# Where the extra piece of a quad stands in two attention loops

## The diff under test

In the first attention (`rope` false) the extra piece goes from the end of step 0 to the end of step 1, in the second (`rope` true) to the end of step 2. In the second, VectorE's two exchanges go from step 2 to step 3 of their quads, and the addition of the residual from step 3 to step 1 of quad r = 1. GpSimd's `lay_values` goes from before the scaling, the split of the maxima and the regrouping to behind them. Everything is computed as before.

```diff
-    beside_of = {(0, 0): "n", (1, 0): "q", (2, 0): "k", (3, 0): "v"}
+    BESIDE = 2 if rope else 1
+    beside_of = {(0, BESIDE): "n", (1, BESIDE): "q", (2, BESIDE): "k", (3, BESIDE): "v"}
...
-                if r == 3 and b < B:
-                    lay_values(b)
                 if by_tokens and i >= 1:
                     scale_sums(i - 1)
                 if i + 2 < QUADS:
                     split_max(i + 2)
                 if by_tokens and i + RING < QUADS:
                     regroup(i + RING)
+                if r == 3 and b < B:
+                    lay_values(b)
...
-                    if b < B and (i % TPB, k) == (0, 0):
+                    if b < B and (i % TPB, k) == (0, BESIDE):
                         turn_tokens(b)
-                    if b < B and (i % TPB, k) == (1, 0):
+                    if b < B and (i % TPB, k) == (1, BESIDE):
                         queries(b)
-                    if b < B and (i % TPB, k) == (2, 0):
+                    if b < B and (i % TPB, k) == (2, BESIDE):
                         keys(b)
-                    if b < B and (i % TPB, k) == (3, 0):
+                    if b < B and (i % TPB, k) == (3, BESIDE):
                         project_values(b)
...
-                    if rope and b - 1 < B and (r, k) == (1, 2):
+                    if rope and b - 1 < B and (r, k) == (1, 3):
                         exchange(b - 1, 0)
-                    if rope and b - 1 < B and (r, k) == (2, 2):
+                    if rope and b - 1 < B and (r, k) == (2, 3):
                         exchange(b - 1, 1)
...
-                    if rope and b < B and (r, k) == (1, 3):
+                    if rope and b < B and (r, k) == (1, 1):
                         add(b)
```

## The program it belongs to

```python
def L0_attn(x, Wq, Wk, Wv):                # first attention, 16 heads of 8
    Q = (x @ Wq.T).reshape(H, b, s, dkh)   # K, V likewise
    atten = softmax(einsum('hbqd,hbkd->hbqk', Q, K))
    out = einsum('hbqk,hbkd->hbqd', atten, V).reshape(b, s, -1)
    ...
def L3_attn(x, Wqkv, bqkv, Wout, bout):    # second attention, 16 heads of 8
    q, k, v = split_heads(x @ Wqkv.T + bqkv)
    q, k = rope(q, cos, sin), rope(k, cos, sin)
    attn = softmax(einsum('bhqd,bhkd->bhqk', q, k) / sqrt(8))
    return (attn @ v) @ Wout.T + bout
```

## The kernel as it stood

| | |
|---|---|
| median of 3 runs | 1894.25 us (1872.02 to 1900.15) |
| profiled execution | 1895.92 us, span 1893.9 us |
| mean granted TensorE clock | 0.825 |
| busy over the span | TensorE 81%, VectorE 64%, ScalarE 55%, GpSimd 38% |
| VectorE L1017, 512 reduces | 612.2 us, 1218 ns each |
| ScalarE L913, 1024 exps | 553.5 us, 598 ns each |
| TensorE L788 / L803 / L813 | 416.8 / 412.9 / 338.8 us |

### One profiled run, no edit

One profiled execution on the slowest core, in us unless ns is written; L12 is line 12 of the kernel. 1 busy time (PEld: TensorE's weight loads), 2 busy tenths in 40 slices (PEclk: granted clock), 3 DMA queues, 4 the chain that ended last, 5 costly groups with the idle time before them and its releaser, 6 DMA issues. The chain is left out here.

```text
span 1893.9 us, 29866 instructions
## 1 busy us (share of the span) xinstructions
PE 1524.7 (81%) x10485; PEld 882.6 (47%) x10485; DVE 1213.7 (64%) x2904; ACT 1039.1 (55%) x2033; POOL 724.0 (38%) x1352
## 2 busy tenths in 40 slices
PE   2999999994448994656733982799999999899997
PEld 1333333331337774546632661244343344577776
DVE  4789989973755553047558534788888688245453
ACT  2478878882523432256624321378878688545453
POOL 3444444413434454156342675333333130112120
PEclk9589989995677655857656996599999699899999
DMA  5122222200030001100024232222222121100000
GB/s 148 49 60 78 70 67 72 69 26 1 0 113 1 6 10 31 30 7 4 1 63 124 37 39 57 89 69 65 62 60 68 42 69 30 47 7 7 12 12 12
DMA packets 94127, 85.81 MB, mean 45 GB/s; under 512 B 44380, under 2 KB 74118, under 8 KB 93850
## 3 DMA queue, kind: packets, MB, share of 16 engines
q1 hardware_dynamic: 83026, 75.64, 14.2%
q0 software_dynamic: 7680, 6.06, 2.0%
q10 hardware_dynamic: 3272, 2.20, 0.4%
HBM read 55.56 MB, written 29.36 MB: 45 GB/s over the span
## 5 line engine op out<-in xcount | busy, mean ns | idle before, releaser
L1017 DVE TENSOR_REDUCE arena<-psum 128x2 f32<-128x1024 f32 x512 | 612.2, 1218 | 106.3 <-PE psum L788 104.7
L913 ACT ACTIVATE arena<-psum 128x512 f32<-128x512 f32 x1024 | 553.5, 598 | 111.4 <-PE psum L803 101.8
L788 PE MATMUL psum<-pairs 33*128 33x512 f32 x1024 | 416.8, 487 | 27.0 <-issue 13.1
L803 PE MATMUL psum<-pairs 35*128 35x512 f32 x1024 | 412.9, 478 | 13.9 <-ACT arena L913 8.7
L813 PE MATMUL psum<-arena 128*32 128x256 f32 x4096 | 338.8, 417 | 2.4
L803 PEld LDWEIGHTS psum<-pairs 35*128 35x128 f32 x1024 | 168.4, 197 | 248.5 <-ACT arena L913 154.6
L788 PEld LDWEIGHTS psum<-pairs 33*128 33x128 f32 x1024 | 169.4, 202 | 50.9 <-DVE arena L1017 27.5
L2535 POOL TENSOR_SCALAR arena<-arena 128x4 f32<-128x4 f32 x112 | 29.7, 265 | 419.6 <-DVE arena L2529 415.2
L813 PEld LDWEIGHTS psum<-arena 128*32 128x32 f32 x4096 | 91.6, 112 | 185.3 <-ACT arena L913 112.0
L2564 ACT ACTIVATE arena<-arena 128x128 f32<-128x128 f32 x216 | 88.7, 483 | 139.6 <-POOL arena L2541 118.5
L691 POOL TENSOR_TENSOR arena<-arena 128x16 fp32r<-128x16 f32 x64 | 14.4, 226 | 320.8 <-DVE arena L1017 320.8
(11 more groups left out here) (432 smaller groups left out, 2390.5 us busy)
## 6 DMA issues: line engine op xcount, KB each, us to landing
L_q_parts<-arena SPq DMA_DIRECT2D x32, 256.0 KB, 3.4
L_k_parts<-arena SPq DMA_DIRECT2D x32, 256.0 KB, 3.2
arena<-L_q_parts SPq DMA_DIRECT2D x128, 64.0 KB
pairs<-L_q_parts SPq DMA_DIRECT2D x128, 64.0 KB
arena<-L_k_parts SPq DMA_DIRECT2D x60, 128.0 KB
pairs<-L_k_parts SPq DMA_DIRECT2D x60, 128.0 KB
arena<-in_L_ffn_w SPq DMA_DIRECT2D x1, 2048.0 KB, 10.7
ec_result<-arena SPq DMA_DIRECT2D x1, 2048.0 KB
```

Source lines behind the costliest of these rows:

```text
L788: last = nc.tensor.matmul(maxes.bank(("max", i, m))[:, 512 * n:512 * n + 512], columns(q9, MAX_ROW, i, g, 128 * (first + n), 128), columns ...
L803: nc.tensor.matmul(acts.bank(name), columns(k9, ROWS, i, g, 128 * k, 128), columns(q9, ROWS, i, g, 0, 512), start=True, stop=True).then_in ...
L913: nc.scalar.activation(prob[:, a:b + 1:b - a, g, :], acts.bank(name).rearrange("p (h t) -> p h t", h=2), ACT.Exp, scale=scale).then_inc(ac ...
L1017: nc.vector.tensor_reduce(neg_max[:, i % 2, 4 * g + first:4 * g + first + 2], maxes.bank(("max", i, m)).rearrange("p (h t) -> p h t", h=2) ...
```

## On the chip

New time over old: 0.9931, so faster.

The kernel after took 1874.8 us (median of 20 runs), the kernel before 1887.5 us beside it (also 20): a ratio of 0.9931, 95% interval 0.9902 to 0.9959. A later comparison gave 1873.8 against 1889.0 us, ratio 0.9899 (0.9855 to 0.9943). Executions of the kernel after spread more: over the runs of both comparisons and of the experiments, 33 of after have a mean of 1878.0 us (median 1874.3) with a standard deviation of 17.7, 61 of before a mean of 1886.6 us (median 1888.4) with 7.8 (with two more that were run for their profiles, 1886.2 us). The ratios leave out runs that lie over 1.5% above the fastest of their kernel, in the second comparison 5 of 12 of the kernel after and none of 17 of the kernel before, so they favour the kernel that spreads more; the means leave out none and differ by 8.6 us. The forecast was 1876 us.

What follows compares the result with a forecast made beforehand. The prediction took VectorE and TensorE to pace both attention loops jointly, with VectorE mostly lacking maximum tiles from TensorE. Gains in the first and second loop, 8 + 10 = 18 us, led to 1876 us, range 1855 to 1898.

Steps and rivals of the forecast that it cites:

- The sum: Both attention loops: 0.35 us a quad in the first, 0.4 in the second, 8 + 10 = 18 us gained.
- What bounds the loops: Both attention loops: VectorE and TensorE pace them jointly; VectorE mostly lacks maximum tiles, 24.1 and 33.6 us waited in two stretches.
- a gain of 8 us: First attention: behind step 1 TensorE should be ahead by up to two tiles, so most of the piece hides; 0.35 us a quad.
- The rival that the prediction named: Both loops: TensorE has no lead at the new place, VectorE waits as long; 1905 us with clock loss; no separate chance given.
- a gain of 10 us: Second attention: behind step 2, after VectorE's normalising and norm statistics, most of the piece hides; 0.4 us a quad.
- The exchange's move: Second attention: the rotary exchange, one step later, delays the operands behind it; part of the 1905 us case, no own size.
- GpSimd's later laying of the values: In the loops: GpSimd's later laying of values has a quad of slack and costs nothing.

## Afterwards

### Why the prediction was right, and where it was not

A quad is one period of a loop (four heads of one sequence, in four steps); 24 of the 32 quads of a loop also prepare a piece of a later sequence: its transposed tokens, or a projection to queries, keys or values. The prediction was 1876 us. Measured were 1874.8 us against 1887.5 us before, ratio 0.9931 (0.9902 to 0.9959), and in a second comparison a ratio of 0.9899 (0.9855 to 0.9943). The direction and the range held. The sum behind it did not, and that the time itself was met to 1.2 us is luck: 18 us were taken off 1894.25 us, a median of three runs, where twenty runs of the kernel before have 1887.5, and of the 18 us the order of the work gives 3.6.

**What bounds the loops.** It was said that VectorE and TensorE pace the loops jointly and that what VectorE lacks are tiles from TensorE. In the first loop TensorE alone paces: in three of the four steps its products (0.66 us) and its pv groups (0.57) follow each other without a gap, and VectorE waits 0.8 to 0.9 us for it in each quad with a projection. In the second loop of the kernel before each held up the other: TensorE stood still for 1.89 of the 13.26 us of a keys' quad, 0.71 and 0.42 of them behind VectorE's extra work. In the kernel after, halving the queries' piece on TensorE (1.05 to 0.63 us) took 0.42 us off its quad in the first loop (11.32 to 10.90) and 0.43 in the second (12.30 to 11.87); cutting ScalarE's copy of the keys from 0.60 to 0.38 us took nothing off. What less work on VectorE would give was not tried.

**The first loop: a gain of 8 us was expected from hiding the piece behind step 1; it lost 2.5.** TensorE has no lead there to hide a piece in. VectorE's wait moved with the piece, from behind step 0 (0.89 us) to behind step 1 (0.78). The transpose of the maxima and the piece cost TensorE 1.07 us together and 1.27 apart, its stall in step 1 fell only from 0.42 to 0.35, and so a quad with queries or keys went from 11.20 to 11.32 us. The rival that the prediction named, that TensorE has no lead at the new place, is what happened in this loop. With the first loop's part of the change alone its four quads took 45.13 us, where the old order takes 44.72.

**The second loop: a gain of 10 us was expected; the quads give 6.1.** This is the main cause of what the order gained. The prediction had the place right, behind VectorE's normalising and norm statistics, where TensorE is ahead. With the piece at step 0 TensorE reached step 3 too early and stood 0.71 us for a bank of the maximum, and 0.42 us more behind VectorE's exchange. With the piece at step 2 and the exchange at step 3 both waits are gone: TensorE's stalls in the keys' quad fell from 1.89 to 0.73 us, and the quad from 13.26 to 12.30. So the piece fills TensorE's own waits; VectorE's waits, on which the forecast was reckoned, fell less, from 33.6 to 28.2 us in a stretch of 255 us. In the last sequence VectorE has no statistics to compute, and there the new order loses 0.4 us. The exchange's move was named as a risk, as it delays the operands; it is a condition of the gain. VectorE's order alone left four quads at 50.28 us (50.25 to 50.28 before), the piece's move alone gave 50.00, both 48.97. With the second loop's part alone, four of its quads took 48.96 us and four of the first loop's the old 44.72; the whole time gave a ratio of 0.9927 (0.9890 to 0.9965), but the means over all runs, 1885.4 and 1887.1 us, do not decide.

**GpSimd's later laying of the values costs nothing**, it was said. In the second loop this holds: with the values laid in the old place and the pieces moved, the tokens' and the values' quads took 11.83 and 12.54 us, as in the kernel after. In the first loop it was not tried alone.

**The sum.** 8 + 10 = 18 us was forecast; the quads give -2.5 + 6.1, about 3.6. The means over all runs, 1886.6 us (61 runs) and 1878.0 us (33 runs), differ by 8.6 us with a standard error of 3.2 (from 17.7 / sqrt 33 and 7.8 / sqrt 61), which lets the 3.6 us stand. The medians differ by more, 12.7 and 15.1 us in the two comparisons, because most executions of the new kernel lie low and a few very high, up to 1920 us; its times spread twice as far. Where the rest beyond 3.6 us comes from, if it is real, is not settled. Single executions differ by how long TensorE's clock was granted at half, 1.2 GHz of 2.4: a quad of 11.61 us with 12.35 us at half clock took 16.99, so a microsecond there costs 0.44. (The Trainium skill, "TensorE: Matmul & The Clock Gate", section Terms, puts the penalty of such time at one half of it; this loop pays a little less.) The first profile of before had 34 us of it in the second loop's middle, so 18.5 us lay between the first two spans, while the third span of before, 1865.9 us, is shorter than two of the three of after. Summed over the loops, time at half clock was 36 and 31 us in the mean with the old orders and 40 and 27 with the new: no gain there. Between the loops, where nothing was changed, the executions with the first loop's new order were 5.7 us shorter in the mean (five against six, ranges that touch); an effect of the new order on the clock there is possible and not shown.

### What to carry to other kernels

Before moving work so that it "hides", find out which engine has no idle time in the steady step: halve the piece on one engine and look whether the period falls by as much. Work of the pacing engine can't be hidden, but it can fill that engine's own waits, so put it where a neighbour is about to hold its buffers, and move what consumes the piece behind it in the same change; here each half alone gave 0.25 us or nothing of 1.28. Check a median period over the whole loop: here the last sequence behaved otherwise, and multiplying the median by six gave 7.7 us where the loop gained 6.1. And where the clock changes between executions, compare the periods of a loop at full clock, which repeat to 0.02 us, before the time of the whole, which has a standard deviation of 8 to 18 us; and put means over all runs beside a ratio that leaves some out.

### What was not expected of the hardware

- Splitting one place of interruption into two cost TensorE 0.20 us: transpose and projection back to back took 1.07 us to the next product (182.05 to 183.12), apart 0.22 + 1.05. Why it costs this was not looked into.
- Products of 33 and 35 rows that stand on different rows of the array overlap: L803 and L788 start 0.01 us apart, 1355.06 and 1355.07, and two such pairs take 0.66 us. The Trainium skill, "TensorE: Matmul & The Clock Gate", section "Part 3: Packing small matmuls — row/col tiling", tells of such overlap; this trace agrees.
- The stretches at half clock differ in length and place between executions of one kernel, though TensorE is busy 97% of both loops. Three profiles of before had two, two and none of 14 us in the middle of the first loop; in three of after the stretch over that loop's start was 68, 44 and 89 us long.
